# Three of four query and value groups leave the prelude of a two-attention kernel

**Profile.** How to read it: one execution, slowest core, us unless ns; L and a number is a source line. 1 busy time by engine, 2 the same in 40 slices (tenths; PEclk the granted TensorE clock), 3 DMA queues, 4 the chain that set the end, 5 groups by cost and what they waited for, 6 DMA issues and landing times. The chain is left out here.

```text
span 2933.6 us, 46648 instructions
## 1 busy us (share of the span) xinstructions
PE 2423.0 (83%) x12672; PEld 1062.4 (36%) x12672; DVE 2521.4 (86%) x2596; ACT 2553.6 (87%) x4753; POOL 1294.2 (44%) x1912
## 2 busy tenths in 40 slices
PE   5578777777777777777776999999999999999997
PEld 2234444334433343333431333333333333333333
DVE  4588888999999999999955999989988998999894
ACT  2499889999999999999955999999999999999994
POOL 1136665455544555545541344334434433443444
PEclk9799999999999999999977999999999999999999
DMA  8511221221211111111001111111111111101100
GB/s 202 150 47 49 54 66 55 69 68 47 62 33 39 39 30 37 32 39 39 28 23 49 42 40 32 38 40 39 29 43 39 33 35 40 42 26 42 39 27 13
DMA packets 197198, 139.15 MB, mean 47 GB/s; under 512 B 92419, under 2 KB 186117, under 8 KB 197126
## 3 DMA queue, kind: packets, MB, share of 16 engines
q1 hardware_dynamic: 197126, 138.28, 17.4%
HBM read 92.04 MB, written 41.94 MB: 46 GB/s over the span
## 5 line engine op out<-in xcount | busy, mean ns | idle before, releaser
L908 DVE TENSOR_REDUCE nmax<-score 128x1 f32<-128x1024 f32 x1024 | 1213.8, 1216 | 174.7 <-PE score L662 157.9
L926 DVE TENSOR_REDUCE nmax<-score 128x1 f32<-128x1024 f32 x1024 | 1197.9, 1213 | 121.0 <-PE score L692 113.8
L1090 ACT ACTIVATE big<-score,nmax 128x1024 f32<-128x1024 f32 x1024 | 1138.5, 1119 | 132.9 <-DVE nmax L908 126.5
L1110 ACT ACTIVATE score<-score,nmax 128x1024 f32<-128x1024 f32 x1024 | 1118.5, 1098 | 38.0 <-DVE nmax L926 35.5
L692 PE MATMUL score<-big,shared 128*128 128x512 bf16 x2048 | 634.8, 396 | 273.4 <-ACT score L1110 264.3
L662 PE MATMUL score<-shared 128*128 128x512 bf16 x2048 | 621.4, 391 | 109.5 <-ACT big L1090 81.5
L642 PE MATMUL bank_g<-big,qw 128*32 128x512 f32 x4096 | 546.2, 606 | 2.3 <-POOL qw L1290 1.3
L662 PEld LDWEIGHTS score<-shared 128*128 128x128 bf16 x2048 | 138.8, 98 | 657.2 <-ACT big L1090 523.0
L1232 POOL TENSOR_TENSOR hid<-hid 128x512 f32<-128x512 f32 x128 | 133.0, 1039 | 515.4 <-ACT hid L1056 515.4
L692 PEld LDWEIGHTS score<-big,shared 128*128 128x128 bf16 x2048 | 136.5, 99 | 564.9 <-ACT score L1110 511.8
L617 PEld LDWEIGHTS bank_f<-xnT,w_fc_sb 128*128 128x128 f32 x2048 | 300.3, 200 | 79.0 <-ACT hid L1056 24.4
(11 more groups left out here) (134 smaller groups left out, 1652.9 us busy)
## 6 DMA issues: line engine op xcount, KB each, us to landing
shared<-q_parts SPq DMA_DIRECT2D x256, 64.0 KB, 2.4
shared<-kb_parts SPq DMA_DIRECT2D x256, 64.0 KB, 2.2
shared<-vb_parts SPq DMA_DIRECT2D x256, 64.0 KB, 2.2
big<-k_parts SPq DMA_DIRECT2D x32, 256.0 KB, 6.5
big<-k_parts SPq DMA_DIRECT2D x64, 128.0 KB, 3.0
kb_parts<-shared SPq DMA_DIRECT2D x96, 64.0 KB, 1.6
vb_parts<-shared SPq DMA_DIRECT2D x96, 64.0 KB, 1.6
shared<-in_x SPq DMA_DIRECT2D x32, 128.0 KB, 2.4
```

The lines of the kernel that those rows point to most:

```text
L908: v.tensor_reduce(nmax[:, par, c // NCH, c % NCH:c % NCH + 1], score[buffers_b[CPT * par + c][0]][:, :], AX.X, ALU.max, negate=True).then_ ...
L926: v.tensor_reduce(nmax[:, par, c // NCH, c % NCH:c % NCH + 1], score[buffers_a[CPT * par + c][0]][:, :], AX.X, ALU.max, negate=True).then_ ...
L1090: a.activation(expo[:, c // NCH, (c % NCH) * CH:(c % NCH + 1) * CH], score[buffers_b[CPT * par + c][0]][:, :], ACT.Exp, bias=nmax[:, par, ...
L1110: a.activation(s[:, :], s[:, :], ACT.Exp, bias=nmax[:, par, c // NCH, c % NCH:c % NCH + 1], accum_out=esum[:, par, c // NCH, c % NCH:c % N ...
```

**Starting point.**

| what | value |
|---|---|
| time, median of 3 | 2932.01 us (2931.88 to 2933.84) |
| profiled execution: its own time, its span | 2935.42 us, 2933.6 us |
| busy over the span: ACT, DVE, PE, POOL | 87%, 86%, 83%, 44% |
| one chunk's maximum on DVE, one exponential on ACT (phase A) | 1213 ns, 1098 ns |
| first 60 us: busy DVE, PE, ACT; DMA | 32.51, 41.50, 14.85 us; 203 GB/s |
| next 60 us: busy DVE, PE, ACT; DMA | 18.84, 20.23, 8.48 us; 196 GB/s |

**Computes.**

```python
x = x + attn_a(layernorm(x))   # 16 heads of 16; see below
x = x + ffn(layernorm(x))      # relu squared, 256 -> 1024 -> 256, then 5 spiking steps
x = x + attn_b(layernorm(x))   # 16 heads, over 256 columns
x = x + ffn(layernorm(x))

def attn_a(x):
    q, k, v = split((x @ w_in.T + b_in).reshape(b, l, h, -1), 3)
    att = softmax(einsum('blhd,bmhd->blmh', q, k) * scale, axis=2)
    return einsum('blmh,blhd->blhd', att, v).reshape(b, l, d) @ w_out.T + b_out
```

**Patch.** The prelude now makes, in this order, keys and queries of group 0 and the keys of groups 1, 2 and 3, and the values of group 0. When all of that is stored, the keys are loaded in five pieces by heads, over the whole sequence, with a semaphore each; tile 0 waits for each piece where its first head begins. Iterations 0, 1 and 2 each make the queries and values of group 1, 2 and 3 (`group_step`), and the slices of the second batch move to iterations 3 to 10. The second batch's keys are loaded in iterations 11 to 15, three heads in four of them and four in one. Inside a slice the order of keys and values changes and its matmuls and copies move to other chunks; GpSimd splits into parts one normalisation later. Twelve iterations are unrolled instead of eight. The buffers of the parts and of the values are now those that the prelude's splits used.

```diff
-KEY_TILES = range(NSL, TPB)
-HEADS_AT = H // len(KEY_TILES)
+N_STEPS = NE - 1 + NSL
+KEY_TILES = range(N_STEPS, TPB)
+HEAD_CUTS = [H * n // len(KEY_TILES) for n in range(len(KEY_TILES) + 1)]
+UNROLLED = N_STEPS + 1
+KEY_LOADS = [(0, 2), (2, 5), (5, 9), (9, 13), (13, 16)]
+EARLY = [(0, KC), (0, 0)] + [(g, KC) for g in range(1, NE)]
...
# SP, prelude
-            for g in range(NE):
-                store_group(g, g, k_parts)
-                if g == 1:
+            for j, (g, m0) in enumerate(EARLY):
+                store_group(g, j, k_parts if m0 else q_parts)
+                if j == 2:
+                    sp.wait_ge(qk_stored[1], 16 * PARTS)
+                    load_q(0, 0)
                     for u in range(2):
                         load_slice(u)
-                sp.wait_ge(qk_stored[g % 2], 16 * PARTS * (g // 2 + 1))
-                load_keys(0, 0, H, g * GROUP, (g + 1) * GROUP, early_keys)
-            for g in range(NE):
-                store_group(g, NE + g, q_parts)
-                store_v(g)
-                if g == 0:
-                    sp.wait_ge(qk_stored[0], 16 * PARTS * (NE // 2 + 1))
-                    load_q(0, 0)
             for r in range(2):
-                sp.wait_ge(qk_stored[r], 16 * PARTS * NE)
-            sp.wait_ge(v_stored, 16 * NE)
+                sp.wait_ge(qk_stored[r], 16 * PARTS * ((len(EARLY) + 1 - r) // 2))
+            for n, (h0, h1) in enumerate(KEY_LOADS):
+                load_keys(0, h0, h1, 0, SEQ, early_keys[n])
+                if n == 0:
+                    store_v(0)
+                if n == 2:
+                    load_q(1, 1)
...
# PE, prelude
-            for g in range(NE):
-                if g < NE - 1:
+            for j, (g, m0) in enumerate(EARLY):
+                if m0 and g < NE - 1:
                     tr(g + 1)
-                project(g, g, KC)
+                project(g, j, m0)
             pe.wait_ge(bias_loaded, 16 * PARTS)
-            for g in range(NE):
-                project(g, NE + g, 0)
-                project_v(g)
+            project_v(0)
...
# PE, in iterations 0 to 2
+            def group_step(g, c):
+                if c in (2, 6):
+                    m = (2, 6).index(c)
+                    need(pe, g_qd, 2 * (g - 1) + m)
+                    need(pe, s_vd, g - 1)
+                    for k in range(KC):
+                        last = mm(bank_g[:, :], w_in_sb[:, k, m * P:(m + 1) * P], pxT[:, g, k, :], start=(k == 0), stop=(k == KC - 1))
+                    last.then_inc(g_q, 1)
+                if c in (10, 11, 14, 15):
+                    s = (10, 11, 14, 15).index(c)
+                    if s == 0:
+                        pe.wait_ge(g_qd, 2 * g)
+                    if s == 2:
+                        pe.wait_ge(g_vd, g)
+                    dst = bank_g[:, (s % 2) * D:(s % 2 + 1) * D]
+                    for k in range(KC):
+                        mm(dst, pxT[:, g, k, s * P:(s + 1) * P], w_in_sb[:, k, 2 * D:3 * D], start=(k == 0), stop=False)
+                    last = mm(dst, ones[:, :], bias[:, 0:D], start=False, stop=True)
+                    if s % 2:
+                        last.then_inc(g_vp, 1)
...
# PE, a slice
-                if c in (2, 3):
-                    s = c - 2
+                if c in (4, 5):
+                    s = c - 4
...
-                if c in (4, 5, 7, 8):
-                    m = (4, 5, 7, 8).index(c)
+                if c in (3, 6, 8, 9):
+                    m = (3, 6, 8, 9).index(c)
...
# PE, in a tile
-                    if b == 0:
-                        pe.wait_ge(early_keys, 128 * NE)
-                    else:
+                    if b == 1:
                         pe.wait_ge(late_keys, 128 * len(KEY_TILES))
                 for c in range(CPT):
                     if i is not None:
+                        for n, (h, _) in enumerate(KEY_LOADS):
+                            if isinstance(i, int) and i == 0 and c == h * NCH:
+                                pe.wait_ge(early_keys[n], 128)
...
+                    if g is not None:
+                        group_step(g, c)
                     if u is not None:
-                        slice_step(u, c)
+                        slice_step(w, u, c)
...
# DVE, prelude
             stats(2)
+            split(0)
             norm(2)
+            split(1)
             stats(3)
-            split(0)
             norm(3)
-            for j in range(1, NE):
+            for j in range(2, len(EARLY)):
                 split(j)
...
-            for j in range(NE, 2 * NE):
-                split(j)
...
# ACT, in iterations 0 to 2
+            def group_step(w, g, c):
+                if c in (2, 6):
+                    m = (2, 6).index(c)
+                    act.wait_ge(g_q, 2 * (g - 1) + m + 1)
+                    if m == 0:
+                        need(act, s_split, 4 * w)
+                    a.activation(g_f[:, m, :], bank_g[:, :], ACT.Identity, bias=bq_scaled[:, m:m + 1], scale=DH ** -0.5) \
+                        .then_inc(g_qd, 1)
+                if c in (10, 14):
+                    ...
# ACT, a slice: values c == 2 -> 4, keys c == 4 -> 5, queries c == 6 -> 8
...
# POOL, in a tile
-                if u is not None:
-                    slice_split(u)
                 if i1 is not None:
                     normalise(i1, 0, ffn_mv, ffn_step, xn[:, :], xin[:, 1 - par, :], ffn_tr, i1).then_inc(ffn_xn, 1)
+                if w is not None:
+                    step_split(w)
```

More of the change, by code:

```diff
@@ L156, in build @@
         s_res = early_x[3].rearrange("p (m n) -> p m n", m=2 * KC)
-        s_parts = early_T[:, 0:PARTS * KC * SLICE].bitcast(BF16).rearrange("p (a m n) -> p a m n", a=PARTS, m=2 * KC)
-        s_vf = early_T[:, 2048:2048 + SLS * D].rearrange("p (s d) -> p s d", s=SLS)
+        s_parts = pparts[1].rearrange("p a m n -> p a (m n)").rearrange("p a (m n) -> p a m n", m=2 * KC)
+        s_vf = pk[1].rearrange("p m n -> p (m n)")
+        s_v = s_vf[:, 0:SLS * D].rearrange("p (s d) -> p s d", s=SLS)
+        g_f = early_x[2].rearrange("p (m n) -> p m n", m=KC)
+        g_v = s_vf.rearrange("p (s d) -> p s d", s=SUB)
         w_out_sb = sb("w_out_sb", [P, KC, D])
@@ L240, in build @@
         qk_stored = [sem(f"qk_stored{r}") for r in range(2)]
-        early_keys, late_keys = sem("early_keys"), sem("late_keys")
+        early_keys = [sem(f"early_keys{n}") for n in range(len(KEY_LOADS))]
+        late_keys = sem("late_keys")
         s_loaded = [sem(f"s_loaded{r}") for r in range(2)]
         s_stats, s_aggr, s_rstd, s_xn, s_tr, s_xTd = (sem(n) for n in ("s_stats", "s_aggr", "s_rstd", "s_xn", "s_tr", "s_xTd"))
-        s_v, s_vd, s_k, s_kd, s_q, s_qd = (sem(n) for n in ("s_v", "s_vd", "s_k", "s_kd", "s_q", "s_qd"))
+        s_vp, s_vd, s_k, s_kd, s_q, s_qd = (sem(n) for n in ("s_vp", "s_vd", "s_k", "s_kd", "s_q", "s_qd"))
+        g_q, g_qd, g_vp, g_vd = (sem(n) for n in ("g_q", "g_qd", "g_vp", "g_vd"))
         s_split, s_stored, sv_stored = sem("s_split"), sem("s_stored"), sem("sv_stored")
@@ L296, in last_tile, with step_at, group_at, steps_stored @@
             return isinstance(n, int) and n in (T - 1, 2 * T - 1)
+        def step_at(it):
+            return it if isinstance(it, int) and it < N_STEPS else None
         def slice_at(it):
-            return it if isinstance(it, int) and it < NSL else None
+            return it - (NE - 1) if step_at(it) is not None and it >= NE - 1 else None
+        def group_at(it):
+            return it + 1 if step_at(it) is not None and it < NE - 1 else None
+        def steps_stored(w):
+            return 16 * PARTS * (min(w, NE - 1) + 2 * max(w - (NE - 1), 0))
         def qkv_bank(i):
@@ L370, in store_v, with store_late_group, store_slice @@
                 sp.dma_start(v_rows[g * GROUP:(g + 1) * GROUP, :].rearrange("(s p) d -> p s d", p=P), pv_sb).then_inc(v_stored, 16)
-            def store_slice(u):
+            def store_late_group(w, g):
+                stand_alone(sp, (s_split, 4 * w + 4))
+                for a in range(PARTS):
+                    sp.dma_start(q_parts[a, :, g * GROUP:(g + 1) * GROUP].rearrange("(m p) n -> p m n", p=P),
+                                 s_parts[:, a, :, :].rearrange("p m n -> p (m n)").rearrange("p (m n) -> p m n", m=KC)) \
+                      .then_inc(s_stored, 16)
+                stand_alone(sp, (s_vd, w + 1))
+                sp.dma_start(v_rows[g * GROUP:(g + 1) * GROUP, :].rearrange("(s p) d -> p s d", p=P), g_v).then_inc(sv_stored, 16)
+            def store_slice(w, u):
                 at = SEQ + u * SLICE
-                stand_alone(sp, (s_vd, u + 1))
-                sp.dma_start(v_rows[at:at + SLICE, :].rearrange("(s p) d -> p s d", p=P), s_vf).then_inc(sv_stored, 16)
-                stand_alone(sp, (s_split, 4 * u + 4))
+                stand_alone(sp, (s_vd, w + 1))
+                sp.dma_start(v_rows[at:at + SLICE, :].rearrange("(s p) d -> p s d", p=P), s_v).then_inc(sv_stored, 16)
```

(127 more changed lines are left out.)

**Estimate beforehand.** Bound by one DMA queue and bf16 conversions until the first score, then by DVE's maxima plus interleaved slices. Terms -51 + 3 + 17 - 3 = -34 give 2898 us, between 2882 and 2914; faster 0.95.

**Effect.** The kernel now needs 1.1% less time.

The changed kernel takes 2900.52 us (median) against 2931.95 us before, a ratio of 0.9887 (95% interval 0.9868 to 0.9907): 31.4 us or 1.1% faster. One of its four executions fell into a slower state (3206.44 us at a granted clock of 0.73 instead of 0.96) and stands in that median, and the three others lie between 2896.19 and 2901.28 us, so that a difference of less than some 3 us between two kernels is not sure. The profiled execution spans 2897.9 us, 35.7 us less than the profiled one before.

What follows compares the result with a forecast made beforehand.

Steps and rivals of the forecast that it cites:

- What bounds the prelude: Until the first score matmul at 115.4 us: the one DMA queue and conversions into bf16 parts; DVE idles 9.9 us before the fourth.
- The first score: End of prelude: store done at 56 us, first two heads of keys landed and first score at 64 us.
- The term of -51 us: Prelude: the first score comes at 64 us instead of 115.4 us, which saves 51 us.
- The 51 for the conversions: Prelude: five conversions of about 4 us each and one normalisation; the last ends at 51 us, an estimate.
- Keys that arrive during tile 0: Tile 0: the other 14 heads, 7 MB, arrive while it computes; 3 us of waiting allowed.
- The way to end slower that the prediction named: Tile 0 starved until some 85 us, eleven steps each 3 us dearer: +20 us, 2952 us; slower had chance 0.03.
- Three more steps: Tiles: eleven iterations carry a step instead of eight, a tile costing 45.7 instead of 40.0 us: 3 x 5.7 = 17 us.
- Spreading the slice: Slice tiles: setting a slice's matmuls and copies further apart may return some 3 us.

**Why the prediction was right, and where two of its sizes were off.**

**The main cause.** The 8 MB of keys no longer have to be loaded ahead of the first tile, nor between the stores. In the kernel before with this order alone (all stores first, then the keys by heads, awaited head by head), work and slices where they were, the time was 2906.73 us, 25.2 us of the measured 31.4. In the changed kernel, with all keys awaited before the first tile, it was 2928.1 us: 27.6 us of the gain are gone. The moved work on top of the order is worth 6.2 us: it starts the first tile 21.1 us earlier (64.8 instead of 86.0 us) and takes 14.9 us back later.

**What bounds the prelude.** The prediction said one transfer queue and the conversions into bf16 parts, which idle for stores behind key loads. The queue is right. DVE had waited 30.7 us for such stores, and 23.0 us for ACT; after, 5.3 us for ACT and none for a store. But the conversions were not a bound of their own while the loads stood between the stores: with the work moved and only the key loads put back there, DVE waited 5.9 us for a store, the last conversion ended at 54.1 us, and the first score still came only at 97.73 us, since each of the last two loads waited for a store that stood behind the load before. It is with the loads out of the way that the conversions set the start. The Trainium skill, on the page "DMA: Bandwidth & Descriptors", in the section "Queues, rings and completion order", says that each transfer engine takes its queue's descriptors in ring order. The trace agrees: with the key loads put back a store of 0.75 MB issued at 58.4 us, right behind 2 MB of keys, had landed only at 68.7 us.

**The first score.** Forecast at 64 us by five conversions to 51, a store to 56 and a load of two heads; measured 63.80, with the last conversion ending at 51.64 and the load issued at 56.37. The term of -51 us is right. The 51 for the conversions is in part luck: five of about 4 us from 25 us on make 45, and the prediction did not work out the other 6; in the trace they start 1.9 us earlier, at 23.20, and 8.7 us of normalisation, statistics and waits stand between them.

**Keys that arrive during tile 0.** Forecast as 3 us of waiting, measured 7.0 us at PE, and 8.0 us of tile 0 (47.45 us against 39.46 with all keys there). What the prediction sized too small is the landing of the other heads: a full queue moved the keys at some 220 GB/s, and when all of them were awaited the first score came only at 102.80 us. Against the same tile in the kernel before, which carried a slice, tile 0 is longer by 5.0 us. The way to end slower that the prediction named, keys that starve tile 0 until some 85 us, came about in its time, as the last wait for keys ended at 82.47 us, but not in its price of 21 us.

**Three more steps.** Forecast 3 x 5.7 = 17 us, as eleven tiles instead of eight carry a step. With a slice wholly as before (chunks and GpSimd's split put back), tiles 1 to 10 of the changed kernel took 465.5 us against 447.8 before, 17.6 us more. This term is right as a sum, but two misses cancel in it. Tiles 1 and 2, which now carry a group's queries and values instead of a slice, took 42.5 and 42.3 us, not 45.7, and are 3.3 us shorter together than before. Tiles 8 to 10, which now carry slices, are 19.9 us longer (143.28 against 123.35 us), 6.6 us each instead of 5.7.

**Spreading the slice.** Forecast to return 3 us; tiles 0 to 10 of the changed kernel are 11.3 us shorter than with the slice wholly as before (502.9 against 514.3 us). This is the term most off, and it hides two. The chunks alone are worth 16 us of those tiles: with the former chunks put back they take 519.3 us, and the kernel 2913.84 us; ACT then waits 1.8 us in every slice tile for the queries that it copies. The later split on GpSimd costs 4.4 us of them (5.0 with the former chunks): with the split put back they take 498.5 us, and the kernel 2890.13 us, the fastest of all. The prediction had not priced the later split. It makes the next slice's rows late: PE stands 2.9 us at the start of every slice tile, against 1.1 us with the split put back.

**The sum.** -51.1 ahead, 6.4 in tile 0 (48.79 with the slice as before, against 42.44), 17.6 and -11.3 make -38.4 us at tile 11, where the trace has -38.5; the four are differences between the same traces, so their sum is an account and no check. Behind it 2.8 us are lost in the profiled execution: 0.9 in tiles 11 to 30, 1.1 in the five tiles about the turn to phase B and 0.8 after them, which was not traced further. So the profiled spans differ by 35.7 us where -34 was forecast (the medians by 31.4): the late keys and this loss took back most of what the rearranged slice gave beyond its 3 us. That the time came so near the forecast is thus in part luck.

**What to carry to other kernels.**

When several stages share one transfer queue, look for stores behind bulk loads: the store frees a buffer late, the next load waits for it, and putting the loads behind all stores, awaited in the order of use, can be worth more than moving work out of the prelude (here 25.2 us against 9.6, each alone). Work that is moved under a busy pipeline is paid at the price of the tiles it lands in, so read that price from tiles as full as those. And when a list of operations is reordered on a helper engine, follow what that engine produces last in the iteration, since the next iteration may begin with it.

**What the runs showed of the hardware.**

The key loads ran at a rate well below that of other transfers, although the transfer engines were full. Stretches of the changed kernel in tile 0 (busy times of the engines, granted clock, share and GB/s last):

```profile
72.00:82.00 10.00, 4.83 (x16) 1.69 (x16) 6.97 (x6) 6.99 (x12) 2.95 (x2) 0.98 1.05 210
...
90.00:98.00 8.00, 5.63 (x23) 2.59 (x24) 7.61 (x8) 7.87 (x16) 0.00 (x0) 1.00 1.04 228
```

And in the kernel before, while the last group of keys was loaded:

```profile
80.00:88.00 8.00, 0.00 (x0) 0.00 (x0) 2.97 (x3) 0.00 (x0) 0.00 (x0) 0.50 1.00 189
```

In the changed kernel they move 210 to 228 GB/s, where the same trace shows 375 and 384 GB/s in slices of 1.5 us behind the keys, about 102 us, in which mostly stores were under way. In the kernel before, whose rows of keys were a quarter as long, it was 189 GB/s while the last group of keys was loaded (80 to 88 us), so with four times longer rows it was higher by about a fifth at most. The Trainium skill, on the page "SBUF — State Buffer", in the section on the port swizzle ("Door 1"), says that the rate depends on how many of the 16 ports the partitions reach; by its formula the 16 partitions of one key load, eight apart, reach 8, and half of its 435 GB/s would be an estimate of 218 GB/s. The trace's 210 to 228 GB/s lie about that number, but no run varied the partitions or set loads against stores, so the cause is not shown.
